# Order of the group boundary and of the start in a pairwise attention pooling kernel

### What is the reference?

```python
row, col = np.triu_indices(F, k=1)
ip = x[:, row, :] * x[:, col, :]
hidden = jax.nn.relu(jnp.einsum('bpd,da->bpa', ip, W_w) + b_w)
logits = jnp.einsum('bpa,a->bp', hidden, W_h) + b_h[0]
a = jax.nn.softmax(logits, axis=1)[:, :, None]
pooled = jnp.sum(a * ip, axis=1)
return pooled @ W_p + b_p
```

### What was edited?

The matmuls that clear the flags follow the last head of a group at once, ahead of chunks 5, 6 and 7 of the next block, which now begin a block's work; ScalarE's copy of the logits waits for them (`logits_opened`), and TensorE waits for the copy (`logits_free`) behind the three chunks, in every block. VectorE finds the maximum in the first block after a group and pools in the second, with the exponentials on ScalarE in the second block, too. `values` has one buffer instead of two, and the loops of SyncE and VectorE hold one group instead of two. At the start, block 0 takes the order of all others (gram matrices with chunk 2), ScalarE scales its x instead of GpSimd, and TensorE runs six matmuls on the identity before and between its first transposes, whose results nobody reads.

```diff
--- before.py
+++ after.py
-    CROSS_AT, FIRST_CROSS_AT = 2, 6
+    CROSS_AT = 2
...
-    FIRST_SLOTS = (1, 0, 2, 1, 2, 0, 1, 2, 0, 1, 0, 2)
     SLOTS = (1, 0, 1, 0, 2, 0, 1, 2, 0, 1, 0, 2)
     GRAM_SLOT = 2
-    X_CHUNK = 2
-    HELD = 8
...
+    HELD = 5
...
-        values = sb("values", [P, 2, 2 * HCOLS])
+        values = sb("values", [P, 2 * HCOLS])
...
+                if not (isinstance(g, int) and g == 0):
+                    sp.wait_ge(pooled_ready, g)
...
-            pool.wait_ge(x_spread, 2)
-            pool.wait_ge(act_spread, 4)
-            pool.wait_ge(wp_col_loaded, 16 * 2)
-            nc.gpsimd.tensor_scalar(x_scaled[:, :, :], x_wide[:, :, 0:FIELDS], wp_col[:, 0:1], None,
-                                    ALU.mult).then_inc(x_scaled_ready, 1)
...
-            def block_work(v, ended=None, more=True):
+            def block_work(v, to_max=None, to_pool=None, more=True):
 
                 multiply(v, 0)
-                if ended is not None:
-                    find_max(ended[0])
+                if to_max is not None:
+                    find_max(to_max)
                 multiply(v, 1)
                 multiply(v, 2)
-                if ended is not None:
-                    pool_group(*ended)
+                if to_pool is not None:
+                    pool_group(to_pool)
                 multiply(v, 3)
                 if more:
                     spread(v + 1)
...
-                act.wait_ge(logits_done, GROUP_STEPS * (g + 1))
+                act.wait_ge(logits_opened, g + 2)
...
-                    if j == 4 and ended is not None:
-                        copy_logits(ended)
-                    if j == 10 and ended is not None:
-                        exponentials(ended, logits_copy[:, :, :])
+                    if j == 4 and to_copy is not None:
+                        copy_logits(to_copy)
+                    if j == 9 and to_exp is not None:
+                        exponentials(to_exp, logits_copy[:, :, :])
...
+            act.wait_ge(x_spread, 2)
+            act.wait_ge(act_spread, 4)
+            act.wait_ge(wp_col_loaded, 16 * 2)
+            nc.scalar.mul(x_scaled[:, :, :], x_wide[:, :, 0:FIELDS], wp_col[:, 0:1]).then_inc(x_scaled_ready, 1)
...
+
+            def run_up(count):
+
+                for _ in range(count):
+                    nc.tensor.matmul(z[:, slot_of(0), 0, 0:P], ident[:, :], ident[:, :], start=True, stop=True)
...
-                for item in ("gram", j):
-                    pe.wait_ge(z_read, reads_before(item, v))
+                if isinstance(v, int) and v == 0:
+                    pe.wait_ge(x_spread, 2)
+                    pe.wait_ge(act_spread, 4)
+                else:
+                    pe.wait_ge(z_read, reads_before("gram", v))
+                pe.wait_ge(z_read, reads_before(j, v))
                 nc.tensor.sem_inc(z_claimed, 1)
                 gram_matrices(v)
                 chunk(v, j)
...
+                        last = nc.tensor.matmul(logits[TILE * q:TILE * (q + 1), b, HCOLS + 1:HCOLS + 3],
+                                                w_tiles[b * D:(b + 1) * D, 0:TILE], w_tiles[b * D:(b + 1) * D, 0:2],
+                                                start=True, stop=True, skip_group_check=True,
+                                                tile_position=(b * D, TILE * q))
+                last.then_inc(logits_opened, 1)
...
-            def block_work(v, following=True):
+            def block_work(g, v, following=True):
...
+                chunks(5, 6, 7)
+                pe.wait_ge(logits_free, g + 1)
                 first_half(v, 0)
                 chunks(8)
                 second_half(v, 0)
@@ -604,25 +612,29 @@
                 first_half(v, 3)
                 chunks(4)
                 second_half(v, 3)
-                chunks(5, 6, 7)
 
             pe.wait_ge(ident_ready, 2)
+            run_up(4)
+            pe.wait_ge(z_cleared, 1)
             for i, (u, batches, slot) in enumerate(FIRST_X):
                 pe.wait_ge(first_x_loaded[i], 16)
                 transpose(slot, u, range(batches.start // 2, batches.stop // 2))
+                if i == 1:
+                    run_up(1)
+            run_up(1)
             pe.wait_ge(w_loaded, 16 * 4)
-            for j in range(FIRST_CROSS_AT):
+            for j in range(CROSS_AT):
                 hidden_layer(0, j)
             cross_work(0)
-            for j in range(FIRST_CROSS_AT + 1, HELD):
+            for j in range(CROSS_AT + 1, HELD):
                 hidden_layer(0, j)
+            pe.wait_ge(logits_free, 1)
             with pe.Fori(0, GROUPS) as g:
-                pe.wait_ge(logits_free, g + 1)
                 nc.tensor.sem_inc(z_claimed, 1)
                 open_logits()
                 with pe.Fori(0, GROUP_BLOCKS - (g + 1) // GROUPS) as m:
-                    block_work(GROUP_BLOCKS * g + m)
-            block_work(BLOCKS - 1, following=False)
+                    block_work(g, GROUP_BLOCKS * g + m)
+            block_work(GROUPS - 1, BLOCKS - 1, following=False)
```

More of the change, by code:

```diff
@@ L65, in bass_pairwise_attention_pooling @@
     PIECES = ((FIRST_FIELD, TILE), (0, FIRST_FIELD))
-    assert GROUP_BLOCKS == 4 and GROUPS % 2 == 0
+    assert GROUP_BLOCKS == 4
     BANK = 512
@@ L77, in bass_pairwise_attention_pooling, with place, slot_of @@
     assert XCOLS <= BANK and CHUNK <= BANK and CHUNK * THIRDS == 2 * PAIRS
[L79 to L85, removed]
-    FIRST_SLOTS = (1, 0, 2, 1, 2, 0, 1, 2, 0, 1, 0, 2)
     SLOTS = (1, 0, 1, 0, 2, 0, 1, 2, 0, 1, 0, 2)
     GRAM_SLOT = 2
-    X_CHUNK = 2
-    HELD = 8
[L93 to L96, removed]
+    HELD = 5
+    def place(item):
+        return CROSS_AT if item == "gram" else item + (item >= CROSS_AT)
+    def slot_of(item):
+        return GRAM_SLOT if item == "gram" else SLOTS[item]
     def reads_before(item, v):
-        everything = (*range(CHUNKS), "gram")
-        slot, at = slot_of(item, v), place(item, v)
-        same = [place(other, v) for other in everything if slot_of(other, v) == slot and place(other, v) < at]
+        others = [place(other) for other in (*range(CHUNKS), "gram") if slot_of(other) == slot_of(item)]
+        same = [at for at in others if at < place(item)]
         if same:
@@ L106, in reads_before @@
             return None
-        return ITEMS * (v - 1) + max(place(other) for other in everything if slot_of(other) == slot) + 1
+        return ITEMS * (v - 1) + max(others) + 1
     FIRST_X = ((0, slice(0, ROW_DUOS), 2), (0, slice(ROW_DUOS, 2 * ROW_DUOS), 0), (1, slice(0, 2 * ROW_DUOS), 2))
@@ L160, in bass_pairwise_attention_pooling @@
         x_rows_zeroed = sem("x_rows_zeroed")
+        z_cleared = sem("z_cleared")
         w_loaded = sem("w_loaded")
@@ L175, in bass_pairwise_attention_pooling @@
         gram_written = [sem(f"gram_written{i}") for i in range(2)]
-        values_loaded = [sem(f"values_loaded{i}") for i in range(2)]
+        values_loaded = sem("values_loaded")
         first_prod_ready = sem("first_prod_ready")
@@ L183, in bass_pairwise_attention_pooling @@
         logits_done = sem("logits_done")
+        logits_opened = sem("logits_opened")
         max_ready = sem("max_ready")
@@ L216, in write_gram @@
             def write_gram(v, slot):
-                sp.wait_ge(z_read, ITEMS * v + place("gram", v) + 1)
+                sp.wait_ge(z_read, ITEMS * v + place("gram") + 1)
                 for u in range(2):
@@ L225, in write_gram, with load_values @@
                                      gram_out[at:at + FIELDS, slot, u, :, 0:OFFSETS]).then_inc(gram_written[slot], 16)
-            def load_values(g, slot):
+            def load_values(g):
+                if not (isinstance(g, int) and g == 0):
+                    sp.wait_ge(pooled_ready, g)
                 for written in gram_written:
@@ L235, in load_values @@
                                         [first.ap[0], [WIDE + 1, FIELDS], [1, OFFSETS]])
-                        sp.dma_start(values[at:at + GROUP_STEPS, slot, 0:PAIRS].rearrange(
-                            "p (i k) -> p i k", k=OFFSETS), bands).then_inc(values_loaded[slot], 16)
+                        sp.dma_start(values[at:at + GROUP_STEPS, 0:PAIRS].rearrange(
+                            "p (i k) -> p i k", k=OFFSETS), bands).then_inc(values_loaded, 16)
             for i, (u, batches, _) in enumerate(FIRST_X):
@@ L256, in _, with group @@
             load(1)
-            def group(g, pairs, last=False):
+            def group(g, last=False):
                 for m in range(GROUP_BLOCKS):
                     v = GROUP_BLOCKS * g + m
-                    if m == GROUP_BLOCKS - 1 and not (isinstance(g, int) and g < 2):
-                        sp.wait_ge(pooled_ready, g - 1)
                     write_gram(v, m % 2)
@@ L266, in group @@
                         load(v + 2)
[L267 to L275, removed]
+                load_values(g)
+            group(0)
+            with sp.Fori(1, GROUPS - 1) as g:
+                group(g)
```

(63 more changed lines are left out.)

### Where does the old version spend its time?

One profiled execution on the slowest core, in us unless ns is written; L12 is line 12 of the kernel. 1 busy time (PEld: TensorE's weight loads), 2 busy tenths in 40 slices (PEclk: granted clock), 3 DMA queues, 4 the chain that ended last, 5 costly groups with the idle time before them and its releaser, 6 DMA issues.

```text
span 1048.9 us, 59118 instructions
## 1 busy us (share of the span) xinstructions
PE 1032.0 (98%) x24849; PEld 481.6 (46%) x24849; DVE 981.7 (94%) x549; ACT 870.6 (83%) x884; POOL 420.5 (40%) x263
## 2 busy tenths in 40 slices
PE   7999999999999999999999999999999999999997
PEld 3445444444554445544455554544444544444542
DVE  8999999999999999999999999999999989999992
ACT  6888887888888888888888888888888888888885
POOL 6253433452334433535333335333433445342331
PEclk9999999999999999999999999999999999999999
DMA  3242243422434234242342523325253242422422
GB/s 52 40 51 43 36 49 42 47 42 37 49 47 49 36 47 47 39 55 32 48 47 35 61 32 50 42 34 59 35 50 47 31 53 40 50 41 37 47 34 26
DMA packets 413979, 45.63 MB, mean 44 GB/s; under 512 B 413915, under 2 KB 413931, under 8 KB 413931
## 3 DMA queue, kind: packets, MB, share of 16 engines
q1 hardware_dynamic: 413611, 45.12, 33.9%
q10 hardware_dynamic: 320, 0.07, 0.0%
HBM read 26.59 MB, written 18.54 MB: 43 GB/s over the span
## 4 chain that ended last, share of the span: by engine, by line
PE 97%; DVE 1%; issue 1%; ACT 0%; DMA 0%; another core or an unknown queue 0%; ACTq 0%; DVEq 0%
PE z L513 61%; PE logits L563 32%; PE z L502 5%; DVE prod L348 1%; DMA first_x_rows<-in_r_x_dram 0%; ACT hidden L431 0%; ACT exps L454 0%; PE logits L553 0%; DVE neg_max L357 0%; DVE weighted L365 0%; PE z L493 0%; PE z L627 0%; DVE x_wide L330 0%; DVE y_all L371 0%
## 5 line engine op out<-in xcount | busy, mean ns | idle before, releaser
L431 ACT ACTIVATE hidden<-z,b_col 128x988 f32<-128x988 f32 x768 | 803.5, 1085 | 149.2 <-PE z L513 145.6
L348 DVE TENSOR_TENSOR prod<-x_wide 128x2964 f32<-128x2964 f32 (+1 forms) x257 | 822.4, 3246 | 2.1 <-PE z L513 1.2
L513 PE MATMUL z<-prod,w_tiles 64*32 64x494 f32 x12288 | 760.4, 576 | 0.3 <-ACT hidden L431 0.2
L292 POOL COPY head_w<-head_cols 128x64 f32<-128x64 f32 x252 | 408.8, 1624 | 604.2 <-PE logits L563 604.0
L563 PE MATMUL logits<-hidden,head_w 64*32 64x371 f32 (+1 forms) x8192 | 442.3, 472 | 5.5 <-PE logits L563 1.8
L513 PEld LDWEIGHTS z<-prod,w_tiles 64*32 64x32 f32 x12288 | 251.1, 106 | 263.6 <-issue 232.7
L563 PEld LDWEIGHTS logits<-hidden,head_w 64*32 64x32 f32 x8192 | 179.1, 106 | 245.5 <-issue 233.9
L319 DVE STREAM_TRANSPOSE x_wide<-x_rows 128x1024 f32<-128x1024 f32 x63 | 78.5, 1246 | 24.4 <-PE z L502 19.1
L502 PEld LDWEIGHTS z<-x_wide,x_scaled 64*39 64x39 f32 x4096 | 45.0, 113 | 40.1 <-issue 40.1
L439 ACT COPY gram_out<-z 103x624 f32<-103x624 f32 x64 | 43.5, 680 | 16.5 <-PE z L502 14.9
L502 PE MATMUL z<-x_wide,x_scaled 64*39 64x39 f32 x4096 | 52.5, 204 | 1.1 <-DVE prod L348 0.6
(11 more groups left out here) (27 smaller groups left out, 29.0 us busy)
## 6 DMA issues: line engine op xcount, KB each, us to landing
x_rows<-in_r_x_dram SPq DMA_DIRECT2D x252, 64.0 KB
gram<-gram_out SPq DMA_DIRECT2D x256, 47.5 KB
gram<-gram_out SPq DMA_DIRECT2D x256, 23.2 KB
values<-gram SPq DMA_DIRECT2D x128, 46.3 KB, 3.5
x_rows<-in_r_x_dram SPq DMA_DIRECT2D x252, 14.0 KB
first_x_rows<-in_r_x_dram SPq DMA_DIRECT2D x2, 78.0 KB
first_x_rows<-in_r_x_dram SPq DMA_DIRECT2D x1, 156.0 KB
w_tiles<-in_L_rec_W_w_dram ACTq DMA_DIRECT2D x4, 16.0 KB, 2.9
```

What stands on the lines that cost most here:

```text
L292: nc.gpsimd.tensor_copy(head_w[:, step % BLOCK_STEPS, :, :], head_cols[:, :, at:at + TILE]).then_inc(head_w_ready, 1)
L348: nc.vector.tensor_tensor(out, one, other, ALU.mult).then_inc(ready, 1)
L431: nc.scalar.activation(hidden[:, i, :, CHUNK * k:CHUNK * (k + 1)], z[:, slot_of(j, v), :, 0:CHUNK], ACT.Relu, bias=b_col[:, 0:1]).then_inc ...
L513: last = nc.tensor.matmul(z[col:col + TILE, slot_of(j, v), b, 0:CHUNK], w_tiles[row:row + D, col:col + TILE], prod[row:row + D, i, first:f ...
```

### What were the times without the change?

| what | us |
|---|---|
| median of 3 runs | 1045.51 (1042.35 to 1046.46) |
| profiled execution, its own time | 1050.66 |
| its span | 1048.9 |
| TensorE (PE) busy | 1032.0 (98%) |
| VectorE (DVE) busy | 981.7 (94%) |
| ScalarE (ACT) busy | 870.6 (83%) |
| GpSimd (POOL) busy | 420.5 (40%) |
| chain that ended last: PE | 97% |
| of it hidden layer (L513), heads (L563), gram (L502) | 61%, 32%, 5% |

### What did the forecast say?

The prediction took TensorE, busy 98% of the span, to bound the kernel; 1045.5 us less 0.9 us from the start, with nothing from steady state, gave 1044.6 us, range 1041.5 to 1048.0.

### Faster or slower?

The kernel needs nearly the same time, 0.22% less.

The kernel with the change took 1040.53 us (median of 17 runs, 1040.00 to 1042.38) beside 1042.79 us for the kernel before (17 runs, 1041.08 to 1046.46): ratio 0.9978, 95% interval [0.9971, 0.9984], so 2.3 us faster. The 1045.51 us that stand ahead of the prediction were the median of the first three runs; with 17 runs the kernel before lies 2.7 us lower. Among the later runs of the kernel before one took 2175.60 us, in a slow state, and no ratio uses it.

A forecast was written before the change was run, and what follows sets the result against it.

The forecast's parts named there:

- the start: Block 0 to block 1: TensorE gains about 1.4 us, of which VectorE's first product for block 1 leaves 0.9 us.
- The step in between: At block 0: TensorE was to reach the first head about 1.4 us earlier.
- in steady state it hardly does: Blocks after the start: the change hardly alters what TensorE does or waits for; block beat 15.87 us, no gain counted.
- The softmax over two blocks: VectorE and ScalarE only spread the softmax; TensorE did not wait for it before, so no gain was counted.
- Moved, they cost the same: Group boundaries: the matmuls that clear the flags cost 0.41 us, fifteen times, about 6 us, before and after the move.
- the way to 1055 us: Each block's first head: wait for free logits costs 0.16 us in 64 blocks if not hidden; slower by over 0.5%: 0.11.

### Why was the prediction right in direction and wrong in size?

**The direction was right, and the start nearly so.** The prediction said that the new start lets TensorE run ahead until VectorE's products for block 1 hold it again, and priced that at 0.9 us. Block 1's first chunk came 0.71 us earlier (23.98 to 23.27 us), its gram matrices 0.68 us (27.02 to 26.34). It starts 0.3 us behind the product's end (19.76 plus 12.82/4 is 22.97 us), a lag that the sum left out. The step in between missed: block 0's first head was to come 1.4 us earlier and came 0.2 us earlier (17.45 to 17.23 us), as TensorE now waited 0.62 us for ScalarE ahead of chunk 5. That cost nothing, because the limit was VectorE's product. With the new start alone the kernel took 1050.65 us beside 1053.17 for the kernel before (ratio 0.9976 [0.9958, 0.9994]) on one chip and 1053.99 beside 1055.58 (0.9991 [0.9977, 1.0005]) on another; these intervals hold 0.7 us and 2.3 us both.

**The step that failed is "in steady state it hardly does".** The prediction took one nearly clean block, 15.87 us from one first head to the next, as the fixed beat of all, and the few microseconds of waits in the list as all that TensorE loses; gaps between matmuls stood in its sum at nothing. But busy time hid them: in the profiled execution before the change 27 of 62 blocks were longer than the clean 15.83 us by over 0.12 us, and all gaps together made 12.1 us, one of them 1.1 us between chunk 8 and the second half of the first head. In the kernel after, 3 of 62 blocks were, and the gaps made 1.8 us.

**The main cause of the measured gain beyond the start is that these gaps became fewer, and TensorE's new order makes them fewer.** That the order gains was measured on two other chips. There the new start and the new order together took 1048.13 and 1050.04 us where the new start alone took 1050.65 and 1053.99: the order gave 2.5 and 4.0 us (ratios to the kernel before 0.9947 [0.9929, 0.9965] and 0.9954 [0.9938, 0.9971]). With the order alone undone, the change turned slower than the kernel before: 1057.00 us beside 1053.17 (ratio 1.0035 [1.0016, 1.0053]) and 1061.27 beside 1055.58 (1.0057 [1.0040, 1.0075]).

On the chip of the first comparison the parts were not run, so the order's share of its 2.3 us is argued. An estimate from its two traces: the profiled execution before took 7.9 us over its median, and if gaps alone make that difference, a median execution has 12.1 less 7.9, that is 4.2 us of gaps. They fell to 1.8 us, which is 2.4 us; with 0.7 us from the start and 0.9 us lost at the flags, that gives 2.2 us, beside 2.3 measured.

**Where the order saves is shown in part.** The interval from chunk 8 to the second half of the first head held 4.7 to 14.4 us of excess in five traces of the old order and 0.0 to 4.2 us in six of the new one. In the old order a head's half and chunk 8 stand between the loop's branch and this place, in the new one three chunks more. But the gaps ahead of chunk 10 and of the gram matrices stand further from the branch, and they were 7.0 us before, 6.7 and 10.0 us with the start alone, 7.3 and 7.6 us with start and order, and 1.9 us in the whole change. On the slower chips the order thus left most of them. Whether they vanished in the whole change by the chip or by the shorter loops was not parted.

**What a gap waits for is not shown.** That TensorE lacks instructions behind the taken branch fits part of it: no other engine of the kernel ended the gap behind chunk 8. The Trainium skill ("Runtime: NRT & Kernel Launch", section "Instruction fetch mechanics") says that a taken branch whose target lies outside the window that the engine holds forces a DMA fetch before it goes on. This case's trace shows no such fetch for each pass of TensorE's loop: the page after the change has 6 instruction packets on queue 8 and 8 on queue 14 in the whole span, for 63 passes. For SyncE the trace agrees that a long loop is loaded again: with two groups in its loop queue 14 had 41 packets, with one 8. That this had cost time was a rival, and it fell: 1040.31 us with the loads, 1040.74 without. Whether the branch's place or the flags' place carries the order's gain was not parted, as both were undone together.

**The softmax over two blocks had no effect that was measured**, as foretold: with it back in one block the kernel took 1040.49 us, beside 1040.74. This was on a chip with few gaps. The prediction's reason, that TensorE did not wait for the softmax before, has one exception in the trace, the 0.40 us for ScalarE at 543.42 us. On chips with many gaps the shorter loops, the single buffer and the softmax together cost 6.4 and 7.3 us in the old order (1057.00 less 1050.65, 1061.27 less 1053.99). The flags' intervals were alike there and the gaps 5.0 and 7.7 us larger; why is open. So what was foretold is not shown for such a chip and that order.

**"Moved, they cost the same" was off by 0.9 us.** The prediction took the flags' 0.41 us from one boundary and multiplied it to about 6 us. Before, the 15 intervals made 5.5 us, and after the change 6.4 us. The wait for free logits ahead of each block's first head, the way to 1055 us, costs nothing: clean blocks take 15.83 us in both kernels.

**The time missed the range by 1 us for two reasons.** Of the 4.1 us between the forecast 1044.6 and the measured 1040.5 us, 2.7 us are the base: 1045.5 us was a median of three runs that spread over 4 us, and the median of 17 is 1042.8 us. The other 1.4 us are the gain, 2.3 instead of 0.9 us. From 1042.8 us the same sum would have given 1041.9 us, inside the range.

### What carries over to other kernels?

When one engine is busy 98% of the span, do not take its wait list as its losses: follow the starts of one repeated instruction through the whole trace and look at which intervals are longer than the shortest, and at which places of the loop. Where instructions stand relative to the loop's branch is then worth an experiment, even when the work stays the same: here a new order gave 2.5 and 4.0 us although it made the flags 3 us dearer. It has to be timed on more than one chip, since the same kernel took 1043 us on one and 1056 us on another. Read a cost from all its occurrences, not from one boundary. Three runs that spread over 4 us are no base for a forecast of 1 us.

### What did the runs show of the hardware?

The same kernel's time differed from chip to chip: medians of 1042.8, 1043.4, 1053.2 and 1055.6 us in four comparisons, at a granted clock of 0.998 to 0.999 in all profiled runs. That scattered gaps in TensorE's own stream make this difference is likely, not shown, as a trace of the kernel before exists from the first chip only: there its profiled execution took 7.9 us over its median, with 12.1 us of gaps, and the kernels on the slower chips had 10.6 to 24.9 us of them, those on the faster ones 1.3 to 2.2 us with the new order. Instruction packets of SyncE's loop, 41 against 8, cost nothing. The 16 matmuls that clear flags took 0.20 to 0.25 us up to the next matmul at most boundaries of the four kernels with the new start and the old order, and 0.41 to 0.48 us in the new order; the cause is open. The five VectorE instructions of block 0's products took 13.33 us with GpSimd's multiplication of 5.35 us beside them (the kernel before) and 12.86 us without it; that the one caused the other was not tried.
